# Two small rsqrts through ScalarE, the FFN's weight loads from another queue, and the transposes of the down projection streamed

## The chip, the cores and the metric

The kernel runs on all 8 NeuronCores of one Trainium2 chip. Every core runs the same program: it has half of one sequence's tokens (2048 rows) for its output and reads all 4096 rows of that sequence. Nothing is sent between cores. The metric is the device time, in microseconds, of the slowest core; lower is better.

## The reference

One transformer layer: pre-norm attention and a gated FFN whose activations and weights are fake-quantised.

```python
def _attn(x, w_qkv, w_fc, b_fc, gamma, beta):        # x: layernorm of the input
    qkv = einsum('bsd,ed->bse', x, w_qkv); q, k, v = split(qkv, 3)
    att = softmax(einsum('bqd,bkd->bqk', q, k) * scaling)
    y = einsum('bqk,bvd->bqd', att, v)               # k and v are separate sums
    h = x + einsum('bqd,ed->bqe', y, w_fc) + b_fc
    return (h - mean(h)) * rsqrt(var(h) + LN_EPS) * gamma + beta

def _act_quant(x):                                   # per row
    scale = 127.0 / clip(max(|x|), 1e-5)
    return clip(round(x * scale), -128, 127) / scale
def _weight_quant(w):                                # per matrix, three values
    scale = 1.0 / clip(mean(|w|), 1e-5)
    return clip(round(w * scale), -1, 1) / scale
def _ffn(x):
    g = silu(_act_quant(x) @ _weight_quant(w_gate).T)
    u = _act_quant(x) @ _weight_quant(w_up).T
    return _act_quant(g * u) @ _weight_quant(w_down).T

x = x + _attn(_layernorm(x), ...)
x = x + _ffn(_layernorm(x))
```

In the second einsum of the attention the sums over k and over v are independent, and a softmax row adds up to one, so the attention's result is the same row for every token: the column sum of v, times w_fc. The kernel computes it that way. The model width is 1024, the inner width 4096.

## The kernel before, in words

The program is written out by hand. `Builder.op` appends an instruction to one engine's list with the semaphore waits that go ahead of it, and each engine runs its list in order. `Builder.dma` appends a DMA to the list of the engine that issues it (`sync`, `scalar` or `gpsimd`); a wait of the DMA is a wait of that list. Every compute instruction of VectorE, ScalarE and GpSimd also waits for the one before it on its engine. All operations are recorded in one helper, so in the profile they all stand at line 35 and are told apart by their tiles.

The stages, in order of time:

1. **Statistics and weight means** (the loop over g from L354, `p0b_tiles_chunk`): layernorm statistics of 4096 rows, and the mean of |w| of the three FFN matrices. Here ScalarE already runs one Sqrt for four tiles (into r1c or mur), between DMAs of wstg that its list issues.
2. **Ternary weights** (`p0c_tiles`): the three matrices are read again, quantised and stored to HBM.
3. **Attention's row** (to L671): column sums, and the row broadcast into fcB.
4. **Epilogue of the attention** (the loop over qt from L673, 16 tiles of 128 rows): x1 = x + layernorm(h). VectorE adds fcB, reduces, computes the rsqrt of the variance with `emit_rsqrt` (L159 to L172: a first guess by integer arithmetic and three Newton steps, 13 instructions on 128x1, 12 of them after the guess), normalises; GpSimd does the gamma and beta products. Beside it `rt_emit` (L576) puts 4 of 64 "rt items" per tile into ScalarE's list: an item loads one or two DMA transposes of a ternary matrix into one of two slots in AR3, waits for them, and stores the slot to s_wg2t, s_wu2t (items 0 to 31, two transposes each) or s_wd2t (items 32 to 63, one transpose each). ScalarE computes nothing in this stage.
5. **q1** (the loop over tt from L747, 16 tiles): layernorm of x1, again with `emit_rsqrt`, per-row scale, rounding; the quantised rows go to s_xq1. ScalarE multiplies by the scale (Copy into ybuf1).
6. **FFN**, in four blocks k of 512 rows. `emit_gate_up(k)` (L848) goes over 8 chunks dc of 512 inner columns. A chunk loads 8 pieces of s_wg2t and 8 of s_wu2t, 128 KB each, into one of two weight buffers, and runs 4 row tiles with 8 gate and 8 up matmuls of 128x512 each, so 64; ScalarE takes each PSUM bank out (Silu, then Copy), VectorE multiplies and keeps the row maximum. `emit_quant2(k)` (L925) quantises the 512x4096 products on VectorE and ScalarE and stores them to s_xq2. `emit_xq2T(k)` (L971) loads them back with 32 DMA transposes. `emit_down(k)` (L981) goes over 32 slices ic: one load of 256 KB from s_wd2t into one of two buffers wdb, and 8 matmuls that add into all 8 PSUM banks; then VectorE adds x1 (loaded again) and GpSimd stores the output.

The order of the blocks is written at the end: gate_up(0), quant2(0), gate_up(1), quant2(1), down(0), gate_up(2), quant2(2), down(1), gate_up(3), quant2(3), down(2), down(3), each quant2 followed by its xq2T. In the list of SyncE stand, in that order, all loads of weights, the transposes and the loads of x1: while one of them waits, all behind it wait.

The FFN's weight load waits for the matmuls of the chunk that used the same buffer:

```python
prev_key = (k, dc - 2) if dc >= 2 else ((k - 1, 6 + dc) if k > 0 else None)
if prev_key is not None:
    wload_w.append(("tM", e_prev_wchunk.get(prev_key)))
lg = None
for ds in range(8):
    lg = b.dma("sync", f"qWG{wsl}",
```

Of the kernel before, what the change touches and what calls it, by code (L numbers as in the profile page):

```python
# [88 lines left out]
def build_program(nc):  # L89
# [69 lines left out]
    def emit_rsqrt(vcol, out, waits=()):  # L159
        vi = vcol.bitcast(I32)  # L160
        oi = out.bitcast(I32)
        t2c = svec[:, 29:30]
        b.op("vector", mk("tensor_scalar", oi, vi, -0.5, 1597463007.0, Alu.mult, Alu.add),
             inc="vV", waits=list(waits))
        ev = None
        for _ in range(3):
            b.op("vector", mk("scalar_tensor_tensor", t2c, out, 1.0, out,
                              Alu.mult, Alu.mult), inc="vV")
            b.op("vector", mk("tensor_mul", t2c, t2c, vcol), inc="vV")
            b.op("vector", mk("tensor_scalar", t2c, t2c, -0.5, 1.5, Alu.mult, Alu.add), inc="vV")  # L170
            ev = b.op("vector", mk("tensor_mul", out, out, t2c), inc="vV")
        return ev  # L172
# [18 lines left out]
    def bw(i):  # L191
        return [bank_gate[i]] if bank_gate[i] else []
# [480 lines left out]
    for qt in range(16):  # L673
        qslot = qt % 2
        xt = xstage[:, qslot * 1024:(qslot + 1) * 1024]
        xw = [("vV", e_cast_last)]
        if qt >= 2:
            xw.append(("vV", prev_ep[qt - 2]["x_done"]))
        ld_x = None
        for q2 in range(2):  # L680
            ld_x = b.dma("sync", f"qXT{qslot}",
                         mk("dma_start", out=xt[:, q2 * 512:(q2 + 1) * 512],
                            in_=x_hbm[qt * 128:(qt + 1) * 128, q2 * 512:(q2 + 1) * 512]),
                         waits=xw if q2 == 0 else ())
# [13 lines left out]
        b.op("vector", mk("tensor_single_scalar", svec[:, 10:11], svec[:, 8:9], 1.0 / D, Alu.mult), inc="vV")  # L698
        b.op("vector", mk("tensor_single_scalar", svec[:, 11:12], svec[:, 9:10], 1.0 / D, Alu.mult), inc="vV")
        b.op("vector", mk("scalar_tensor_tensor", svec[:, 12:13], svec[:, 10:11], 1.0,  # L700
                          svec[:, 10:11], Alu.mult, Alu.mult), inc="vV")
        b.op("vector", mk("tensor_sub", svec[:, 12:13], svec[:, 11:12], svec[:, 12:13]), inc="vV")
        b.op("vector", mk("tensor_single_scalar", svec[:, 12:13], svec[:, 12:13], LN_EPS, Alu.add), inc="vV")
        emit_rsqrt(svec[:, 12:13], svec[:, 14:15])
        ev_t2 = b.op("vector", mk("tensor_scalar", t2scr, hbuf, svec[:, 10:11], svec[:, 14:15],
                                  Alu.subtract, Alu.mult), inc="vV")
        t2b = AR4[:, 3072:4096]
        b.op("gpsimd", mk("tensor_mul", t2b, t2scr, gam_lo[:, :]), inc="gP",
             waits=[("vV", ev_t2)])
# [37 lines left out]
    for tt in range(16):  # L747
# [26 lines left out]
        emit_rsqrt(svec[:, 4:5], svec[:, 6:7])  # L774
# [73 lines left out]
    def emit_gate_up(k):  # L848
# [10 lines left out]
        for dc in range(8):  # L859
# [8 lines left out]
                wload_w.append(("tM", e_prev_wchunk.get(prev_key)))  # L868
            lg = None
            for ds in range(8):  # L870
                lg = b.dma("sync", f"qWG{wsl}",
                           mk("dma_start", out=wgb[wsl][:, ds * 512:(ds + 1) * 512],
                              in_=s_wg2t[ds * 128:(ds + 1) * 128, dc * 512:(dc + 1) * 512]),
                           waits=wload_w if ds == 0 else ())
            lu = None
            for ds in range(8):
                lu = b.dma("sync", f"qWU{wsl}",
                           mk("dma_start", out=wub[wsl][:, ds * 512:(ds + 1) * 512],
                              in_=s_wu2t[ds * 128:(ds + 1) * 128, dc * 512:(dc + 1) * 512]),
                           waits=wload_w if ds == 0 else ())  # L880
            for tl in range(4):
# [28 lines left out]
                bank_gate[bu] = ("sC", esu)  # L910
                pw = [("sC", esu)]
                if k >= 2 and dc == 0 and tl == 0:
                    pw.append(("tM", e_down_mm.get(k - 2)))
                ev_p = b.op("vector", mk("tensor_mul", prod_ap(k, tl, dc), sgs, uss),
                            inc="vV", waits=pw)
                e_prev_prod[0] = ev_p
# [4 lines left out]
                     inc="vV")  # L921
            e_prev_wchunk[(k, dc)] = last_mm
        e_gu_done[k] = last_mm

    def emit_quant2(k):  # L925
        last_v = None
        for tl in range(4):
# [11 lines left out]
            for sub in range(4):  # L939
# [6 lines left out]
                if KDBG:  # L946
# [19 lines left out]
            b.dma("gpsimd", "qGX2",  # L966
                  mk("dma_start", out=s_xq2[tt * 128:(tt + 1) * 128, :], in_=prod_tt(k, tl)),
                  waits=[("vV", last_v)])
        e_q2_done[k] = last_v

    def emit_xq2T(k):  # L971
        last = None
        w = [("qGX2", 16 * 4 * (k + 1))]
        for ic in range(32):
            last = b.dma("sync", f"qQ2T{k % 2}",
                         mk("dma_start", out=xq2T_ap(k, ic),
                            in_=s_xq2[k * 512:(k + 1) * 512, ic * 128:(ic + 1) * 128],
                            transpose=True), waits=w if ic < 2 else ())
        e_xq2T[k] = last

    def emit_down(k):  # L981
        e_wd = {}
        for ic in range(32):
            wsl = ic % 2
            w = [(f"qQ2T{k % 2}", e_xq2T[k])]
            if k == 0 and ic <= 1:
                w += e_rt_all
            if ic >= 2:
                w.append(("tM", e_wd[ic - 2]))
            elif k > 0:  # L990
                w.append(("tM", e_wd_prev.get(30 + ic)))
# [16 lines left out]
            e_wd[ic] = em
# [131 lines left out]
```

How the kernel before makes its waits and increments, by code:

```python
        def thunk(E):  # L61
            for s, v in waits:
                E.wait_ge(sems[s], v)
            ins = fn(E)
            if inc_pair is not None:
                ins.then_inc(sems[inc_pair[0]], inc_pair[1])
# [17 lines left out]
        def thunk(E):  # L84
            E.wait_ge(sems[sem], val)
```

## Time and profile before

| | us |
|---|---|
| median of 2 runs | 3873.57 (3868.57 to 3878.57) |
| the profiled execution's own time | 3847.12 |
| span of its slowest core, core 2 | 3845.6 |
| spans of the eight cores | 3814.2 to 3845.6 |
| TensorE busy in the span | 858.8 (22%) |
| VectorE busy | 1608.5 (42%) |
| ScalarE busy | 271.9 (7%) |
| GpSimd busy | 273.3 (7%) |

Times in the profile are from the span's start on core 2. Busy shares are means over stages with different limits, so a stage is read by itself: who is busy in it, and what ends the idle time of the others. "ACTq" and "SPq" rows are DMAs that ScalarE's and SyncE's lists issue; a row's time is that of issuing, not of the transfer. In a timeline row the square bracket tells how long the engine sat idle before it and what released it.

### The profile page before, as it was taken

The page shows a single profiled execution, that of the slowest core. Times are in us where ns is not written, and L with a number is a line of the kernel's source. Part 1 is how long each engine was busy: PE and PEld are TensorE (multiplying, and loading weights), DVE is VectorE, ACT ScalarE, POOL GpSimd, SP SyncE. Part 2 cuts the span into 40 slices and gives each one's busy share as a digit, 9 for nine tenths or more (in the row PEclk, how much of TensorE's full clock was granted, in tenths as well). Part 3 has the DMA queues.
Part 4 walks back from the last instruction along what each step waited for, and adds up shares of the span by engine and source line. Part 5 has one row for each costly group of instructions (what it writes and reads, how often), then busy time and mean ns, then how long its engine had stood idle before and what let it go on. Part 6 is the DMA issues. An engine that isn't in the chain of part 4 may idle for free.

```text
span 3845.6 us, 22277 instructions; the slowest of 8 cores (3814.2 to 3845.6 us)
## 1 busy us (share of the span) xinstructions
PE 858.8 (22%) x3809; PEld 432.0 (11%) x3852; DVE 1608.5 (42%) x3228; ACT 271.9 (7%) x346; POOL 273.3 (7%) x424
## 2 busy tenths in 40 slices
PE   1212110000000012000000380092056503590065
PEld 1212110000000000000000130041022201240022
DVE  4555533333233323444577638336602580138300
ACT  0000000000000000000000131031002210031000
POOL 1111110000000001333200000000000000000000
PEclk9999999999999995555555695596588856895599
DMA  4444444333633336876211330250136203540244
GB/s 120 131 131 138 125 157 128 102 98 98 126 102 95 97 82 142 189 176 159 71 41 41 107 110 22 77 164 23 52 104 173 67 32 96 150 127 22 71 132 126
DMA packets 487115, 404.26 MB, mean 105 GB/s; under 512 B 252481, under 2 KB 424513, under 8 KB 484930
## 3 DMA queue, kind: packets, MB, share of 16 engines
q10 hardware_dynamic: 235008, 176.23, 17.2%
q1 hardware_dynamic: 236034, 163.66, 16.2%
q0 software_dynamic: 15936, 62.93, 4.4%
q14 instruction: 99, 0.81, 0.1%
q8 instruction: 38, 0.62, 0.1%
HBM read 251.67 MB, written 96.47 MB: 91 GB/s over the span
## 4 chain that ended last, share of the span: by engine, by line
DVE 35%; DMA 24%; PE 16%; issue 8%; SPq 6%; ACTq 6%; POOL 3%; DVEq 2%; ACT 1%; POOLq 0%
DVE AR L35 17%; PE pb L35 16%; DVE p0scr L35 7%; SPq L35 6%; ACTq L35 6%; DVE svec L35 5%; DMA AR<-s_wd2t 4%; DMA wstg<-w_up 4%; DMA wstg<-w_down 4%; DMA wstg<-w_gate 3%; DMA s_x<-AR 3%; POOL AR L35 2%; DVE p0f L35 2%; DVEq L63 2%; DVE qi L35 1%
## 5 line engine op out<-in xcount | busy, mean ns | idle before, releaser
L35 PE MATMUL pb<-AR 128*128 128x512 bf16 (+1 forms) x3029 | 703.4, 389 | 1620.3 <-DMA AR<-s_wg2t 938.8
L35 PEld LDWEIGHTS pb<-AR 128*128 128x128 bf16 (+1 forms) x3072 | 305.0, 99 | 2019.2 <-issue 1706.0
L35 DVE TENSOR_TENSOR AR<-AR 128x1024 f16<-128x1024 f16 (+2 forms) x464 | 295.6, 637 | 461.4 <-ACT AR L35 349.8
L35 DVE TENSOR_SCALAR p0scr<-wstg,tcols 128x1024 bf16<-128x1024 f32 x192 | 144.6, 753 | 503.3 <-DMA wstg<-w_up 173.9
L35 DVE SCALAR_TENSOR_TENSOR AR<-pb,a2d,AR 128x512 f32<-128x512 f32 x32 | 24.0, 751 | 503.6 <-DMA AR<-s_x 482.8
L35 PE MATMUL pb<-ones_cf,xstage 128*128 128x1 f32 x512 | 113.4, 352 | 403.0 <-DVE xstage L35 403.0
L35 DVE SCALAR_TENSOR_TENSOR p0f<-wstg 128x512 f32<-128x512 f32 x192 | 132.9, 692 | 136.3 <-DMA wstg<-w_gate 40.8
L35 PEld LDWEIGHTS pb<-ones_cf,xstage 128*128 128x128 f32 x512 | 111.6, 331 | 404.7 <-issue 404.7
L35 DVE TENSOR_SCALAR AR<-AR 128x1024 f16<-128x1024 f16 x320 | 136.7, 427 | 34.3 <-DVE AR L35 0.5
L35 ACT ACTIVATE wstg<-wstg,s1c 128x1024 f32<-128x1024 f32 x16 | 18.4, 1147 | 1687.0 <-DVE a1u L35 1687.0
L35 DVE TENSOR_REDUCE svec<-AR 128x1 f32<-128x512 f16 (+1 forms) x160 | 126.8, 793 | 24.9 <-DMA AR<-s_x 7.5
L35 ACT ACTIVATE AR<-pb,a1g 128x512 f16<-128x512 f32 x128 | 87.9, 687 | 569.9 <-PE pb L35 562.1
L35 DVE SCALAR_TENSOR_TENSOR p0scr<-p0scr 128x1024 bf16<-128x1024 bf16 (+1 forms) x96 | 117.6, 1225 | 10.4 <-DVE p0scr L35 0.5
L35 POOL DMA_DIRECT2D s_xq<-AR x32 | 17.2, 536 | 1408.0 <-DVE svec L35 951.1
L35 PE MATMUL pb<-AR,colsum_cb 128*1 128x512 f16 x32 | 18.2, 619 | 420.9 <-DVE colsum_lo L35 377.4
L35 ACT ACTIVATE AR<-AR,s2c 128x1024 f16<-128x1024 f16 x64 | 73.5, 1148 | 454.4 <-DVE AR L35 269.7
L35 PE MATMUL pb<-rowt,ones_rf 1*128 1x1 f32 x6 | 1.7, 343 | 452.4 <-DVE rowt L35 452.4
L35 ACT ACTIVATE AR<-pb,a1u 128x512 f16<-128x512 f32 x128 | 88.0, 687 | 128.9 <-PE pb L35 128.5
L35 DVE SCALAR_TENSOR_TENSOR AR<-AR 128x1024 bf16<-128x1024 f32 (+2 forms) x64 | 78.8, 1232 | 7.1 <-DVE musq L35 0.5
L35 POOL TENSOR_TENSOR AR<-AR 128x1024 f32<-128x1024 f32 x32 | 67.8, 2119 | 180.9 <-DVE AR L35 178.6
L35 POOL TENSOR_TENSOR wacc<-wacc,svec 128x1 f32<-128x1 f32 x192 | 47.4, 247 | 430.3 <-DVE p0f L35 415.2
L35 DVE TENSOR_REDUCE musq<-AR 128x1 f32<-128x1024 f32 x32 | 39.0, 1220 | 91.6 <-DMA AR<-x_full 89.1
(106 smaller groups left out, 733.9 us busy)
## 6 DMA issues: line engine op xcount, KB each, us to landing
wstg<-w_gate ACTq DMA_DIRECT2D x256, 128.0 KB, 2.5
wstg<-w_up ACTq DMA_DIRECT2D x256, 128.0 KB, 2.6
wstg<-w_down ACTq DMA_DIRECT2D x256, 128.0 KB, 2.7
AR<-s_wg2t SPq DMA_DIRECT2D x256, 128.0 KB, 2.6
AR<-s_wu2t SPq DMA_DIRECT2D x256, 128.0 KB, 3.0
AR<-s_wd2t SPq DMA_DIRECT2D x128, 256.0 KB, 2.7
AR<-x_full POOLq DMA_DIRECT2D x64, 256.0 KB, 4.4
AR<-s_x SPq DMA_DIRECT2D x64, 256.0 KB, 3.6
```

The source lines that it names most:

```text
L35: return getattr(E, meth)(*args, **kw)
L63: E.wait_ge(sems[s], v)
```

## The change

Four things are changed.

- Both uses of `emit_rsqrt` (in the loops over qt and over tt) become: a reciprocal on VectorE, a Sqrt on ScalarE, and two Newton steps (8 instructions) on VectorE. The helper is removed.
- The loads of s_wg2t, s_wu2t and s_wd2t are issued by ScalarE's list in place of SyncE's. They stand at the same place in the program text: the loads of chunk dc ahead of the ScalarE operations of chunk dc, the loads of down(k) in down(k).
- `emit_xq2T` is gone. Each slice ic of down(k) issues its own DMA transpose on SyncE, into one of four buffers in AR3, and waits for the matmuls of slice ic-4.
- In quant2 each store of s_xq2 also waits for the store before it; and the first product of gate_up(k), k of 2 or more, waits for the stores of quant2(k-2) in place of the matmuls of down(k-2).

```diff
-        emit_rsqrt(svec[:, 12:13], svec[:, 14:15])
+        ev_r = b.op("vector", mk("reciprocal", svec[:, 13:14], svec[:, 12:13]), inc="vV")
+        es_s = b.op("scalar", mk("activation", svec[:, 14:15], svec[:, 13:14], Act.Sqrt),
+                    inc="sC", waits=[("vV", ev_r)])
+        first = True
+        for _ in range(2):
+            b.op("vector", mk("scalar_tensor_tensor", svec[:, 15:16], svec[:, 14:15], 1.0,
+                              svec[:, 14:15], Alu.mult, Alu.mult), inc="vV",
+                 waits=[("sC", es_s)] if first else ())
...
-                lg = b.dma("sync", f"qWG{wsl}",
+                lg = b.dma("scalar", f"qWG{wsl}",
...
-                lu = b.dma("sync", f"qWU{wsl}",
+                lu = b.dma("scalar", f"qWU{wsl}",
...
-                    pw.append(("tM", e_down_mm.get(k - 2)))
+                    pw.append(("qGX2", 16 * 4 * (k - 1)))
...
-    def emit_xq2T(k):
...
+    xqTb = [AR3[:, 6144 + s * 512:6656 + s * 512].bitcast(F16) for s in range(4)]
+    xqT_sem = ["qQ2T0", "qQ2T1", "qQT0", "qQT1"]
...
+            ts_ = ic % 4
+            tw = []
+            if ic == 0:
+                tw.append(("qGX2", 16 * 4 * (k + 1)))
+            if ic >= 4:
+                tw.append(("tM", e_wd[ic - 4]))
+            elif k > 0:
+                tw.append(("tM", e_wd_prev.get(28 + ic)))
+            ld_t = b.dma("sync", xqT_sem[ts_],
+                         mk("dma_start", out=xqTb[ts_],
+                            in_=s_xq2[k * 512:(k + 1) * 512, ic * 128:(ic + 1) * 128],
+                            transpose=True), waits=tw)
+            w = []
...
-            ld = b.dma("sync", f"qWD{wsl}",
+            ld = b.dma("scalar", f"qWD{wsl}",
```

What this does to the lists of the engines is seen at three places. First, ScalarE's list at the start of gate_up(0), before. AR2 holds the weight buffers and the evacuated tiles, pb0 to pb3 are PSUM banks, a1g marks the Silu and a1u the Copy:

```order
L35 ACTIVATE AR2<-pb0,a1g 128x512
L35 ACTIVATE AR2<-pb1,a1u 128x512
L35 ACTIVATE AR2<-pb2,a1g 128x512
L35 ACTIVATE AR2<-pb3,a1u 128x512
L35 ACTIVATE AR2<-pb0,a1g 128x512
```

and the same place now:

```order
L35 ACTIVATE wstg<-wstg,s1c 128x1024
L35 DMA AR2<-s_wg2t 128x512 x8
L35 DMA AR2<-s_wu2t 128x512 x8
L35 ACTIVATE AR2<-pb0,a1g 128x512
L35 ACTIVATE AR2<-pb1,a1u 128x512
L35 ACTIVATE AR2<-pb2,a1g 128x512
L35 ACTIVATE AR2<-pb3,a1u 128x512
L35 ACTIVATE AR2<-pb0,a1g 128x512
L35 ACTIVATE AR2<-pb1,a1u 128x512
L35 ACTIVATE AR2<-pb2,a1g 128x512
L35 ACTIVATE AR2<-pb3,a1u 128x512
L35 DMA AR2<-s_wg2t 128x512 x8
```

The 16 loads of a chunk now stand between the last evacuation of the chunk before and the first of their own chunk. Second, ScalarE's list at the start of the attention's epilogue, before (s_wd2 is the store of the last ternary tile, s_wg2 the source of the transposes):

```order
L35 DMA s_wd2<-p0scr 128x1024
L35 DMA_TRANSPOSE AR3<-s_wg2 128x1024 x2
L35 DMA s_wg2t<-AR3 128x2048
L35 DMA_TRANSPOSE AR3<-s_wg2 128x1024 x2
L35 DMA s_wg2t<-AR3 128x2048
```

and now:

```order
L35 DMA s_wd2<-p0scr 128x1024
L35 ACTIVATE svec<-svec 128x1
L35 DMA_TRANSPOSE AR3<-s_wg2 128x1024 x2
L35 DMA s_wg2t<-AR3 128x2048
L35 DMA_TRANSPOSE AR3<-s_wg2 128x1024 x2
L35 DMA s_wg2t<-AR3 128x2048
L35 DMA_TRANSPOSE AR3<-s_wg2 128x1024 x2
L35 DMA s_wg2t<-AR3 128x2048
L35 DMA_TRANSPOSE AR3<-s_wg2 128x1024 x2
L35 DMA s_wg2t<-AR3 128x2048
L35 ACTIVATE svec<-svec 128x1
```

One Sqrt of a tile (svec) has moved in ahead of every four rt items. Third, SyncE's list from the end of gate_up(1) to gate_up(2), before (AR1 takes the transposes of down, AR4 the rows of x1):

```order
L35 DMA AR2<-s_wu2t 128x512 x8
L35 DMA_TRANSPOSE AR1<-s_xq2 128x512 x32
L35 DMA AR2<-s_wd2t 128x1024 x32
L35 DMA AR4<-s_x1 128x512 x8
L35 DMA_TRANSPOSE AR2<-s_xq1 128x512 x8
L35 DMA AR2<-s_wg2t 128x512 x8
```

and now, from the start of the FFN:

```order
L35 DMA_TRANSPOSE AR2<-s_xq1 128x512 x16
L35 DMA_TRANSPOSE AR3<-s_xq2 128x512 x32
L35 DMA AR4<-s_x1 128x512 x8
L35 DMA_TRANSPOSE AR2<-s_xq1 128x512 x8
L35 DMA_TRANSPOSE AR3<-s_xq2 128x512 x32
```

SyncE keeps the transposes and x1; the 32 transposes of a block are now those of down(k) itself, one per slice.

## Rows read from the trace of the kernel before

**Rows 1.** The page: busy time of each engine.

```profile
PE 858.8 (22%) x3809; PEld 432.0 (11%) x3852; DVE 1608.5 (42%) x3228; ACT 271.9 (7%) x346; POOL 273.3 (7%) x424
```

**Rows 2.** Stretches: length, busy us by engine, TensorE clock, DMA share, GB/s.

```profile
1499.00:1888.00 389.00, 0.00 (x0) 0.00 (x0) 172.84 (x417) 0.00 (x0) 147.08 (x80) 0.50 0.67 161
2199.00:2295.00 96.00, 95.53 (x438) 43.50 (x445) 36.03 (x86) 38.81 (x57) 0.00 (x0) 1.00 0.44 132
2770.00:2810.00 40.00, 0.00 (x0) 0.00 (x0) 0.00 (x0) 0.00 (x0) 0.00 (x0) 0.50 0.45 101
2820.00:2890.00 70.00, 53.95 (x228) 22.27 (x226) 0.00 (x0) 0.00 (x0) 0.00 (x0) 0.98 0.36 105
2900.00:2904.00 4.00, 0.00 (x0) 0.00 (x0) 1.50 (x2) 0.00 (x0) 0.29 (x1) 0.50 1.20 301
```

**Rows 3.** Timeline of the statistics: start, length, engine, operation.

```profile
103.14 0.20 ACT L35 ACTIVATE r1c<-musq 128x4 f32<-128x4 f32 x1 [66.09 <-DVE musq L35]
103.22 9.02 ACTq L35 DMA_DIRECT2D wstg<-w_gate  x11
103.52 0.16 DVE L35 SCALAR_TENSOR_TENSOR sqs<-r1c 128x4 f32<-128x4 f32 x1 [0.52 <-ACT r1c L35]
```

**Rows 4.** Epilogue: transposes of items 4, 32 and 60; the fcB adds.

```profile
1499.19 2.83 ACTq L35 DMA_TRANSPOSE AR<-s_wg  x2
...
1703.14 1.46 ACTq L35 DMA_TRANSPOSE AR<-s_wd  x1
...
1830.38 1.23 ACTq L35 DMA_TRANSPOSE AR<-s_wd  x1
...
L35 DVE TENSOR_TENSOR AR<-AR,fcB x16: 1224/1226/2890, 1500.4 to 1864.8; 128x1024 f32<-128x1024 f32 x16
```

**Rows 5.** Timeline, SyncE's issues and TensorE at gate_up(0) and gate_up(1).

```profile
2198.76 3.64 SPq L35 DMA_DIRECT2D AR<-s_wg2t  x8
...
2498.13 3.84 SPq L35 DMA_DIRECT2D AR<-s_wg2t  x8
2502.07 3.70 SPq L35 DMA_DIRECT2D AR<-s_wu2t  x8
...
2521.67 4.59 SPq L35 DMA_DIRECT2D AR<-s_wg2t  x8
...
2505.11 3.57 PE L35 MATMUL pb<-AR 128*128 128x512 bf16 x8 [209.75 <-DMA AR<-s_wg2t]
2509.33 20.89 PE L35 MATMUL pb<-AR 128*128 128x512 bf16 x94 [0.65 <-DMA AR<-s_wu2t]
```

**Rows 6.** Timeline: last Copies of q1 and quant2(1); ends of quant2(0) and quant2(1).

```profile
2185.44 1.15 ACT L35 ACTIVATE wstg<-wstg,s1c 128x1024 f32<-128x1024 f32 x1 [17.56 <-DVE a1u L35]
...
2440.48 0.69 DVE L35 TENSOR_TENSOR AR<-AR 128x1024 f16<-128x1024 f16 x1
...
2749.75 1.15 ACT L35 ACTIVATE AR<-AR,s2c 128x1024 f16<-128x1024 f16 x1 [7.09 <-DVE AR L35]
...
2763.00 0.69 DVE L35 TENSOR_TENSOR AR<-AR 128x1024 f16<-128x1024 f16 x1
```

**Rows 7.** Timeline: transposes ahead of down(0), its first and last matmuls.

```profile
2768.45 41.54 SPq L35 DMA_TRANSPOSE AR<-s_xq  x32
...
2813.18 5.28 PE L35 MATMUL pb<-AR 128*128 128x512 f16 x16 [194.90 <-DMA AR<-s_wd2t]
...
2891.82 1.89 PE L35 MATMUL pb<-AR 128*128 128x512 f16 x8 [0.64 <-DMA AR<-s_wd2t]
```

**Rows 8.** DMA issues: size and median us to landing; last, s_wu2t's min/median/max.

```profile
AR<-s_wd2t SPq DMA_DIRECT2D x128, 256.0 KB, 2.7
AR<-s_x SPq DMA_DIRECT2D x64, 256.0 KB, 3.6
...
xstage<-x_full SPq DMA_DIRECT2D x32, 256.0 KB, 5.0
...
DMA to landing us min/median/max: 2.4/3.0/7.1
```

More of the change, by code:

```diff
@@ L157, in build_program @@
     svec = sb("svec", [P, 32], F32)
[L159 to L172, printed above, removed]
     wacc = sb("wacc", [P, 4], F32)
@@ L703, in build_program @@
         b.op("vector", mk("tensor_single_scalar", svec[:, 12:13], svec[:, 12:13], LN_EPS, Alu.add), inc="vV")
-        emit_rsqrt(svec[:, 12:13], svec[:, 14:15])
+        ev_r = b.op("vector", mk("reciprocal", svec[:, 13:14], svec[:, 12:13]), inc="vV")
[6 more added lines that the diff above has]
+                 waits=[("sC", es_s)] if first else ())
+            first = False
+            b.op("vector", mk("tensor_mul", svec[:, 15:16], svec[:, 15:16], svec[:, 12:13]), inc="vV")
+            b.op("vector", mk("tensor_scalar", svec[:, 15:16], svec[:, 15:16], -0.5, 1.5,
+                              Alu.mult, Alu.add), inc="vV")
+            b.op("vector", mk("tensor_mul", svec[:, 14:15], svec[:, 14:15], svec[:, 15:16]), inc="vV")
         ev_t2 = b.op("vector", mk("tensor_scalar", t2scr, hbuf, svec[:, 10:11], svec[:, 14:15],
@@ L773, in build_program @@
         b.op("vector", mk("tensor_single_scalar", svec[:, 4:5], svec[:, 4:5], LN_EPS, Alu.add), inc="vV")
-        emit_rsqrt(svec[:, 4:5], svec[:, 6:7])
+        ev_r = b.op("vector", mk("reciprocal", svec[:, 5:6], svec[:, 4:5]), inc="vV")
+        es_s = b.op("scalar", mk("activation", svec[:, 6:7], svec[:, 5:6], Act.Sqrt),
+                    inc="sC", waits=[("vV", ev_r)])
+        first = True
+        for _ in range(2):
+            b.op("vector", mk("scalar_tensor_tensor", svec[:, 7:8], svec[:, 6:7], 1.0,
+                              svec[:, 6:7], Alu.mult, Alu.mult), inc="vV",
+                 waits=[("sC", es_s)] if first else ())
+            first = False
+            b.op("vector", mk("tensor_mul", svec[:, 7:8], svec[:, 7:8], svec[:, 4:5]), inc="vV")
+            b.op("vector", mk("tensor_scalar", svec[:, 7:8], svec[:, 7:8], -0.5, 1.5,
+                              Alu.mult, Alu.add), inc="vV")
+            b.op("vector", mk("tensor_mul", svec[:, 6:7], svec[:, 6:7], svec[:, 7:8]), inc="vV")
         b.op("vector", mk("tensor_scalar", ln2s, xi, svec[:, 2:3], svec[:, 6:7],
@@ L923, in emit_gate_up @@
         e_gu_done[k] = last_mm
+    q2_st_prev = [None]
     def emit_quant2(k):
@@ L965, in emit_quant2 @@
                 last_v = b.op("vector", mk("tensor_add", srcp, g2b, g3b), inc="vV")
-            b.dma("gpsimd", "qGX2",
-                  mk("dma_start", out=s_xq2[tt * 128:(tt + 1) * 128, :], in_=prod_tt(k, tl)),
-                  waits=[("vV", last_v)])
-        e_q2_done[k] = last_v
-    def emit_xq2T(k):
[L972 to L979, printed above, removed]
+            sw_ = [("vV", last_v)]
+            if q2_st_prev[0] is not None:
+                sw_.append(("qGX2", q2_st_prev[0]))
+            q2_st_prev[0] = b.dma("gpsimd", "qGX2",
+                                  mk("dma_start", out=s_xq2[tt * 128:(tt + 1) * 128, :],
+                                     in_=prod_tt(k, tl)),
+                                  waits=sw_)
+        e_q2_done[k] = last_v
+    xqTb = [AR3[:, 6144 + s * 512:6656 + s * 512].bitcast(F16) for s in range(4)]
+    xqT_sem = ["qQ2T0", "qQ2T1", "qQT0", "qQT1"]
     def emit_down(k):
@@ L984, in emit_down @@
             wsl = ic % 2
-            w = [(f"qQ2T{k % 2}", e_xq2T[k])]
+            ts_ = ic % 4
[11 more added lines that the diff above has]
+            w = []
             if k == 0 and ic <= 1:
@@ L999, in emit_down @@
                     bank = tl * 2 + eh
-                    w0 = [(f"qWD{wsl}", ld)] + (bw(bank) if ic == 0 else [])
+                    w0 = [(f"qWD{wsl}", ld), (xqT_sem[ts_], ld_t)] + (bw(bank) if ic == 0 else [])
                     em = b.op("tensor",
                               mk("matmul", pb[bank][:, :],
-                                 xq2T_ap(k, ic)[:, tl * 128:(tl + 1) * 128],
+                                 xqTb[ts_][:, tl * 128:(tl + 1) * 128],
                                  wdb[wsl][:, eh * 512:(eh + 1) * 512],
@@ L1046, in build_program @@
     emit_quant2(0)
-    emit_xq2T(0)
     emit_xq1T(1)
@@ L1050, in build_program @@
     emit_quant2(1)
-    emit_xq2T(1)
     emit_down(0)
@@ L1055, in build_program @@
     emit_quant2(2)
-    emit_xq2T(2)
     emit_down(1)
@@ L1060, in build_program @@
     emit_quant2(3)
-    emit_xq2T(3)
     emit_down(2)
```

## The prediction

> **What bounds the kernel now.** I read the page's busy times first: no engine is busy half of the span (VectorE 42%, TensorE 22%, [rows 1]), so the kernel is a chain of stages, and each has to be read alone. The table of stretches gives that [rows 2]. In the epilogue of the attention VectorE is busy 173 of 389 us beside a DMA share of 0.67. In a running gate_up TensorE is busy 95.5 of 96 us at clock 1.00: there it is the bound, and seven chunks of 64 matmuls fill the 96 us, so a chunk takes 13.8 us, and a matmul 0.216 us at 2.4 GHz. Between quant2 and down nothing computes for 40 us: only transposes run. Then I read the timeline at the seams, since the change moves what stands in a list behind what.
>
> **Weight loads in ScalarE's list.** Before, the loads of chunk dc+1 are issued as soon as their buffer is free, one chunk ahead. Now 16 loads stand behind the last Copy of chunk dc, which waits for the last matmul of chunk dc. The question is whether an ACTIVATE that waits also holds the DMAs behind it. The trace says it does: a Sqrt that waited 66.09 us for VectorE starts at 103.14, and the first of 11 DMAs behind it is issued at 103.22, though their own waits had been over for long; it did not have to wait for the Sqrt's 0.20 us either [rows 3]. So the loads of a chunk start about 0.2 us after the last matmul T0 of the chunk before, and nothing of them is hidden.
>
> The chunk, step by step: the first s_wg2t load is issued at T0+0.2. From there to the first gate matmul it took 2505.11 - 2498.13 = 7.0 us, and from the first s_wu2t load to the first up matmul 2509.33 - 2502.07 = 7.3 [rows 5]. Issuing goes at 0.45 us each from ScalarE's list too (11 within 9.02 us, with waits among them [rows 3]); I keep SyncE's 3.84 us for 8. So gate begins at T0+7.2, up at T0+0.2+3.9+7.3 = T0+11.4. The 8 gate matmuls of the first tile fit in between. TensorE has then stood still for 7 us; in the gap behind down(0) its granted clock was 0.50 (1.2 GHz) at 2900, 6 us after the last matmul [rows 2, 7], and after a restart 8 matmuls took 3.57 us [rows 5]. I let the 8 up matmuls run at half clock too (3.4 us) and the other 48 at 2.4 GHz (10.4 us): the chunk ends at T0+25.2, against 13.8. If the clock is back for the up group, as in rows 5, it is 23.5; if s_wu2t lands as its slowest row (7.1 us for 3.0, [rows 8]), near 28.7. 28 chunks follow another one: 28 x 11.4 = **+319 us**.
>
> First chunks: in gate_up(0) the loads go out at 2185.5, behind the last Copy of q1 [rows 6], so chunk 0 ends at 2210.5; before, it was over at 2198.8, when SyncE could issue into its buffer [rows 5]: +11.7. In gate_up(1) the loads no longer stand behind the 40 transposes that wait for quant2(0): they go out behind quant2's last Copy, 14 us before quant2 ends (2763.7 - 2749.8, [rows 6]), the first tiles' matmuls are done by the end of quant2 at 2441.2, and the rest follows in some 9 us. Chunk 0 ends at 2450 and not at 2521.7 [rows 5, 6]: -71.5. In gate_up(2) and (3) the weights lie ready, but the x transposes still come behind x1 on SyncE, so only the 7.0 us of the s_wg2t load go: -7 each. Together **-74**.
>
> **Down.** Before, the 32 transposes take 41.5 us and nothing else runs [rows 2, 7]; then 32 slices take 2893.7 - 2813.2 = 80.5 us, 2.5 each, with 1.7 of matmul: two buffers of 256 KB whose load takes 2.7 us to land [rows 7, 8]. Now transposes run beside the slices, four buffers deep, so the wd load stays the bound; the transposes can only slow it. The nearest row with plain loads beside transposes is x_full in the epilogue, 5.0 us against 3.6 for the same size from s_x1 mostly without them [rows 8]. 1.4 us more per load and two buffers: +0.7, 3.2 us a slice, 102.4 us a block. The bounds are 2.5 (transposes free) and (80.5 + 41.5)/32 = 3.8 (nothing overlaps). Down(0) to (2) begin 14 us before the end of the quant2 ahead of them, first matmul 3.2 us after the load: they end 102.4 - 10.7 = 91.7 us after that quant2, where it was 2893.7 - 2763.7 = 130: -38 each. Down(3) follows down(2) as before, only slower: +22. Sum **-92**.
>
> The Trainium skill (DMA: Bandwidth & Descriptors, "Issuing engines are not separate DMA queues") speaks against this part: DMAs from ScalarE and SyncE run on the same 16 engines, and a second issuer saves only issue time. If transfers bounded it, down would take the sum of both. The trace agrees only half: the shares are 0.45 for the transposes alone and 0.36 in down [rows 2], 0.81 together, so there is room with longer landings.
>
> **The Sqrt in the epilogue.** Per tile 13 short instructions at a pitch of 0.27 us (3.5 us) become a reciprocal, the hop to ScalarE (VectorE idle 0.52 us there, [rows 3]) and 8 more: 2.9, so -0.6. But the Sqrt of tile n stands behind the four rt items of tile n-1. Four items with two transposes take (1703.14 - 1499.19)/28 x 4 = 29.1 us, four of the others 18.2 [rows 4]; a tile takes VectorE (1864.8 - 1500.4)/15 = 24.3 [rows 4]. For the first 8 steps the tile follows ScalarE: 8 x 4.9 = +39; for the other 7 it is 0.6 shorter: -4. Sum **+35**. Its bounds: +10 if the items run at the undisturbed pace of issue and landing, +50 if the stores of x1 collide more. In q1 ScalarE is free: 16 x 0.6 = **-10**. I add nothing for Sqrt and Copy alternating on ScalarE there. The longer wait of quant2's stores and the new wait of the first product are for things long past: 0.
>
> **Sum.** 319 - 74 - 92 + 35 - 10 = +178 us on the profiled 3847.1: 4025. The runs shown have a median of 3873.6, 26 above the profiled execution, so I forecast 3873.6 + 178 = **4052 us**, 4.6% slower. A measurement tells about 2% (77 us) from no change.
>
> **Rivals.**
> - *The list runs ahead* (faster). If an ACTIVATE waited beside the list and the DMAs behind it went out, chunks would stay at 13.8: 4052 - 319 = 3733. It decides at the last Copy of each chunk. Against it stand rows 3. The Trainium skill (Perfetto Trace Analysis, "DVE / Act Engine Instruction") has this very rule: such an instruction is pushed into a wait queue and the sequencer goes on before the semaphores are satisfied. Rows 3 contradict it for this program, whose waits stand ahead of the instruction. 4%.
> - *Every bound falls on the good side* (within 2%): clock back for every up group (28 x -1.7 = -48), slices at 2.5 (-90), epilogue at +10 (-25): 4052 - 163 = 3889. For it: the fast restart in rows 5 and the DMA share under 1. Against: three things at once. 10%.
> - *Down adds up* (still slower): 3.8 a slice, 4 x 19.6 = +78: 4130. For it: the shared engines; against: the shares of rows 2. 13%.
> - *The clock stays at 1.2 GHz through whole chunks*: 11.4 + 56 x 0.427 = 35.3 a chunk, +10.1 each for 29: 4345. For it: 7 us of idle in 25; against: rows 5, where 94 matmuls after the restart took 20.89 us, full speed. 3%.
> - The forecast: 70%.
>
> The range leaves out the far ends: 3945 (two of the good bounds) to 4180 (down adds up and slower landings). Faster by over 2%: 0.04, within 2%: 0.10, slower: 0.86.
>
> **What would show it.** In gate_up: ScalarE's list issues s_wg2t within 0.3 us of the last Copy's start, a chunk pitch near 25 us, TensorE idle about 7 us per chunk on s_wg2t and again on s_wu2t, clock well below 1.00. In the epilogue: VectorE idle on ScalarE's svec, about 5 us a tile, in tiles 1 to 8 only. In down: no stretch of bare transposes, a pitch near 3.2. I am wrong if loads of a chunk are issued before the chunk ahead is done, if the pitch is under 20, or if the time is made up in the seams.

## The result and the profile after

The changed kernel takes 3971.9 us (median of 11 runs, 3948.6 to 3991.1), the kernel before in the same session 3871.6 us. The ratio is 1.026, 95% interval 1.022 to 1.030: slower by 100 us, where 178 were forecast. The sign, the stages and their order came out as predicted; gate_up was priced too high, and down's gain too low. (One of the four executions of x10 below had one die slower than the other, and its time is left out.)

The page of the changed kernel gives the busy time of each engine:

```profile
PE 949.1 (24%) x3809; PEld 441.1 (11%) x3852; DVE 1586.8 (40%) x3100; ACT 278.4 (7%) x378; POOL 269.3 (7%) x424
```

Against [rows 1] VectorE lost 22 us of work and ScalarE gained 6.5, and the kernel is slower: it isn't slower by having more work. The count of matmuls is the same and their busy time is 90 us longer, with a lower granted clock in the stretches below.

Two rows of the waits of TensorE say where the time went (us in total, times, longest):

```profile
PE pb L35 <- DMA AR<-s_wg2t: 1065.7, 30, 713.2
PE pb L35 <- DMA AR<-s_wd2t: 506.4, 91, 135.3
```

Of the 30 waits for s_wg2t one is the whole time ahead of the FFN (713.2) and one the start of gate_up(1) behind quant2(0) (139.4); the other 28 are the chunks that follow another chunk, 213.1 us together, 7.6 each.

The stretches that answer to [rows 2] (length, busy us by engine, TensorE clock, DMA share, GB/s): epilogue, seven chunks of gate_up(0), quant2(1), down(0).

```profile
1520.00:1925.00 405.00, 0.00 (x0) 0.00 (x0) 158.38 (x350) 3.24 (x16) 143.15 (x78) 0.50 0.71 158
2251.00:2426.00 175.00, 114.85 (x438) 46.66 (x447) 35.58 (x84) 38.47 (x56) 0.00 (x0) 0.80 0.32 84
2754.00:2883.00 129.00, 0.00 (x0) 0.00 (x0) 103.19 (x189) 17.99 (x16) 1.59 (x3) 0.50 0.06 25
2885.00:2987.00 102.00, 71.18 (x256) 26.07 (x256) 9.25 (x16) 0.00 (x0) 0.53 (x1) 0.91 0.66 155
```

The same seven chunks took 96 us at clock 1.00 before and take 175 at 0.80. The bare transposes of 40 us are gone: down(0) starts at 2885, 11 us before quant2(1) ends. The third row is one that I had not asked for of the kernel before: 129 us in which TensorE does nothing and the DMA engines are used to 0.06. It comes back below.

How a chunk starts, ScalarE's list at the end of chunk 0 of gate_up(0):

```profile
2249.68 0.69 ACT L35 ACTIVATE AR<-pb,a1g 128x512 f16<-128x512 f32 x1 [1.09 <-PE pb L35]
2251.36 0.69 ACT L35 ACTIVATE AR<-pb,a1u 128x512 f16<-128x512 f32 x1 [0.98 <-PE pb L35]
2251.48 3.71 ACTq L35 DMA_DIRECT2D AR<-s_wg2t  x8
2255.33 3.72 ACTq L35 DMA_DIRECT2D AR<-s_wu2t  x8
```

The last Copy waits 0.98 us for its matmul, and the first load goes out 0.12 us after the Copy's start, not one chunk earlier. TensorE then, three chunks:

```profile
2260.74 16.16 PE L35 MATMUL pb<-AR 128*128 128x512 bf16 x63 [9.54 <-DMA AR<-s_wg2t]
2284.13 3.57 PE L35 MATMUL pb<-AR 128*128 128x512 bf16 x8 [7.23 <-DMA AR<-s_wg2t]
2288.31 11.97 PE L35 MATMUL pb<-AR 128*128 128x512 bf16 x52 [0.61 <-DMA AR<-s_wu2t]
...
2308.45 3.57 PE L35 MATMUL pb<-AR 128*128 128x512 bf16 x8 [7.53 <-DMA AR<-s_wg2t]
2313.35 13.54 PE L35 MATMUL pb<-AR 128*128 128x512 bf16 x54 [1.33 <-ACT AR L35]
```

It stands still for 7.2 to 9.5 us at each chunk; the first 8 matmuls then take 3.57 us (0.446 each: 1.2 GHz), and 52 up to the end 11.97 (0.230 each: nearly all at 2.4). The pitch from one last matmul to the next is 22.7 to 26.0 us over the 28 chunks, mean 24.3, where it was 13.8.

The stages side by side, in us of the profiled executions. "Stage" is cut at events that both kernels have; the predicted column is that of the forecast's terms.

| stage | before | after | measured | predicted |
|---|---|---|---|---|
| start to the first fcB add (untouched) | 1500.4 | 1520.9 | +20.5 | 0 |
| epilogue, first to last fcB add | 364.4 | 393.8 | +29.4 | +35 |
| last fcB add to q1's last Copy | 320.6 | 309.8 | -10.8 | -10 |
| gate_up(0), from that Copy | 109.9 | 202.1 | +92.2 | +91.5 |
| end of quant2(0) to end of gate_up(1) | 177.1 | 177.7 | +0.6 | +8.3 |
| down's end to gate_up's end, (2) and (3) | 282.8 | 407.6 | +124.8 | +145.6 |
| end of quant2 to down's end, (0) and (1) | 265.6 | 179.4 | -86.2 | -76 |
| end of quant2(3) to end of down(3) | 219.1 | 184.9 | -34.2 | -16 |
| tail | 23.4 | 22.9 | -0.5 | 0 |

They add up to +136 us, of which +115 lie in stages that the change touches.

### The profile page after: what moved, and what is told of

Read it like the earlier page. It is cut to its first block, busy times and chain, and to the rows that moved or that the text cites. A ratio compares the mean times of both kernels' runs of the same rounds, so it can differ in the third digit from the quotient of the medians.

```text
span 3981.7 us, 23180 instructions; the slowest of 8 cores (3911.9 to 3981.7 us)
## 1 busy us (share of the span) xinstructions
PE 949.1 (24%) x3809; PEld 441.1 (11%) x3852; DVE 1586.8 (40%) x3100; ACT 278.4 (7%) x378; POOL 269.3 (7%) x424
## 4 chain that ended last, share of the span: by engine, by line
DMA 30%; DVE 29%; PE 17%; ACTq 11%; issue 8%; POOL 2%; DVEq 1%; ACT 1%; SPq 1%; POOLq 0%
PE pb L35 17%; DVE AR L35 14%; ACTq L35 11%; DVE p0scr L35 7%; DMA AR<-s_wd2t 5%; DMA wstg<-w_down 4%; DMA wstg<-w_up 4%; DMA wstg<-w_gate 4%; DVE svec L35 3%; DMA AR<-s_wg 2%; DMA AR<-s_wu 2%; DVE p0f L35 2%; DMA AR<-s_wu2t 1%; DMA AR<-s_wg2t 1%; POOL AR L35 1%
## 5 line engine op out<-in xcount | busy, mean ns | idle before, releaser
L35 PE MATMUL pb<-AR 128*128 128x512 bf16 (+1 forms) x3029 | 794.5, 414 | 1645.5 <-DMA AR<-s_wg2t 1065.7
L35 PEld LDWEIGHTS pb<-AR 128*128 128x128 bf16 (+1 forms) x3072 | 314.0, 104 | 2126.3 <-issue 1837.4
```

## The experiments

Eleven kernels ran. x1 to x8 take the change apart or test what binds down; x9 to x11 were made after x8 had shown something that no term of the forecast had in it.

A ratio is to the kernel before in the same session. In the sessions that one took 3852 to 3876 us, so a difference of two medians from different sessions is good to some 20 us. The slowest core also carries what no edit touches: from the start to the first fcB add the cores of one execution take 1475 to 1536 us (x11). So I give the FFN by itself too where it decides something: from q1's last Copy to the last matmul, the mean of the eight cores of a profiled execution. It is 1624.5 us in the kernel before and 1709.1 in the changed one.

**x1, one chunk ahead.** The changed kernel, with the order of the program text alone altered: the loads of chunk dc+1 stand ahead of the ScalarE operations of chunk dc.

```diff
+        load_chunk(0)
         for dc in range(8):
+            if dc < 7:
+                load_chunk(dc + 1)
+            lg, lu = chunk_ld[dc]
```

> The changed kernel, with the loads of chunk dc+1 written ahead of the ScalarE operations of chunk dc; all loads still come from ScalarE's list. Theory (a waiting ACTIVATE holds the DMAs behind it, and nothing else is wrong with that list): the chunk pitch falls from 24.0 us to 14 to 16.5 (ScalarE issues for 7.5 us of each chunk and evacuates in the rest), 28 chunks, so about 3972 - 28 x 8.7 = 3730 us, and faster than the kernel before. Rival (loads issued by ScalarE are slow or are in the way of the evacuations wherever they stand): the pitch stays above 20 and the time above 3870.

Measured: 3736.8 us, ratio 0.968 (0.962 to 0.975). Same engine, same loads, same waits for the same buffers; only what stands ahead of them in the list differs, and 235 us go (197 in the FFN by itself). ScalarE's list and TensorE in gate_up(0) of x1:

```profile
2227.88 0.69 ACT L35 ACTIVATE AR<-pb,a1u 128x512 f16<-128x512 f32 x1 [0.73 <-PE pb L35]
2227.95 3.69 ACTq L35 DMA_DIRECT2D AR<-s_wg2t  x8
2231.73 3.75 ACTq L35 DMA_DIRECT2D AR<-s_wu2t  x8
2235.70 0.69 ACT L35 ACTIVATE AR<-pb,a1g 128x512 f16<-128x512 f32 x1 [7.12 <-issue]
...
2236.53 13.97 PE L35 MATMUL pb<-AR 128*128 128x512 bf16 x64 [1.89 <-ACT AR L35]
2253.28 13.97 PE L35 MATMUL pb<-AR 128*128 128x512 bf16 x64 [2.78 <-ACT AR L35]
2269.15 13.97 PE L35 MATMUL pb<-AR 128*128 128x512 bf16 x64 [1.89 <-ACT AR L35]
```

The wait for s_wg2t is gone. A second, smaller one stands in its place: ScalarE spends 7.5 us on issuing 16 loads, and in that time the Silu that would free a bank isn't run ([7.12 <-issue]). TensorE runs four groups of 8 matmuls ahead into the four banks and then waits 1.9 us for ScalarE. The pitch is 15.9 us in most chunks, up to 20.5 in a few, and 13.4 in the last of each block, behind which no loads stand: 16.2 in the mean, not 13.8.

**x2, gate_up's loads back on SyncE.**

```diff
-                lg = b.dma("scalar", f"qWG{wsl}",
+                lg = b.dma("sync", f"qWG{wsl}",
...
-                lu = b.dma("scalar", f"qWU{wsl}",
+                lu = b.dma("sync", f"qWU{wsl}",
```

> The changed kernel, with the s_wg2t and s_wu2t loads back in SyncE's list; s_wd2t stays with ScalarE, the streamed transposes and the Sqrt stay. Theory: pitch 13.8 again, 28 x 10.2 = 286 us less, 12 more at the first chunk of gate_up(0), and the seams gained by the change are kept: about 3972 - 290 = 3680 us, ratio to before 0.95. Rival (the streamed transposes or the Sqrt cost a good part of the loss): over 3800.

Measured: 3681.5 us, ratio 0.950 (0.946 to 0.953), on the expected number. The pitch is 13.8 us again, and gate_up(2) and (3) take 113.0 and 112.3 us from first to last matmul (before 117.2 and 112.4). So the loads on ScalarE cost 290 us (285 in the FFN) and the rest of the change is a gain. x1 stands 55 us above x2, and 88 in the FFN: ScalarE's own issuing makes 28 chunks by 2.4 us, 67, and the rest lies at the first chunks of the blocks.

**x3, the same from the other side.** The kernel before, with only these loads on ScalarE's list.

> The kernel before, with only the s_wg2t and s_wu2t loads moved to ScalarE's list. Theory: 28 x 10.2 + 12 - 3 x 7 = +277 us, 4150. Rival (the pitch of 24 comes from transposes or wd loads of the same change in the shared queues): under 4000.

Measured: 4131.8 us, ratio 1.067 (1.062 to 1.072): +256 us on the kernel before of that session. The cost doesn't need the rest of the change. It is 34 us less than in it by the medians and 11 less in the FFN (274 for 285), so most of the 34 is not of this edit.

**x4 and x5, the Sqrt.** x4 is the changed kernel with the old VectorE chain in both loops, x5 the kernel before with the new one.

> The changed kernel with the integer guess and three Newton steps back in both loops. Theory: the epilogue of the attention (first to last fcB add) is back at 364 us from 394, q1 is 11 us longer: 18 us less in all, about 3954, and VectorE no longer waits on ScalarE's svec. Rival (the Sqrt's hop costs nothing, the 29 us came from slower transposes): the epilogue stays at 394.

> The kernel before with only the Sqrt change (one Sqrt on ScalarE ahead of one VectorE reciprocal instead of the VectorE chain, in both loops); all loads stay where they were. Theory: in the epilogue ScalarE's Sqrt stands behind its rt evacuations and their wait, the x16 fcB adds then span about 385 us (372 with the old chain, 382 and 386 in the two runs with the new one), +13 us, up to +29; in q1 the stretch from the last fcB add to the last Copy falls by 11 us. Sum +2 to +18 us on the kernel before, about 3880. Rival: ScalarE's table must be loaded anew at each change between Sqrt and Copy, 32 times or more, and the kernel is over 3920 us.

Measured: x4 3949.7 us, ratio 1.021 (1.015 to 1.026), 22 us under the changed kernel (18 were expected), with intervals that overlap; x5 3859.6 us, ratio 0.999 (0.996 to 1.002), which is -17 to +9 us, where +2 to +18 were expected. On the whole kernel neither run resolves what the Sqrt is worth. Its two halves can be seen in the traces. The row of the fcB adds in x5 (min/median/max ns, first and last start):

```profile
L35 DVE TENSOR_TENSOR AR<-AR,fcB x16: 1225/1226/2903, 1529.1 to 1904.8; 128x1024 f32<-128x1024 f32 x16
```

and in the changed kernel:

```profile
L35 DVE TENSOR_TENSOR AR<-AR,fcB x16: 1224/1226/1226, 1520.9 to 1914.7; 128x1024 f32<-128x1024 f32 x16
```

The 16 adds span 375.7 and 393.8 us, where they span 364.4 before [rows 4]. One core is a poor measure of this. As a mean of the eight cores, the span is 367.9 to 370.6 us in the six profiled executions with the old chain in the epilogue, and 382.3 to 393.3 in the seven with the Sqrt; the means are 369 and 389. So the Sqrt costs 20 us in the epilogue, and the +29 of the first pair is more than its share. In q1, from the last add to the last Copy, the same means are 320.7 to 321.0 us with the old chain and 309.4 to 311.4 with the Sqrt: 10 us gained. A cost of 10 us is left, too small for the medians to show. The rival of a table load at each change between Sqrt and Copy is out: this row of the changed kernel, from ScalarE's groups, has two loads in all, beside 32 Sqrt.

```profile
L35 ACT ACT_TABLE_LOAD x2 | 2.6, 1283 | 45.5 <-DVE musq L35 36.1 <-PE pb L35 9.4
```

**x6, what binds a slice of down.** x2 with four buffers for s_wd2t in place of two.

```diff
-            wsl = ic % 2
+            wsl = ic % 4
...
-            if ic >= 2:
-                w.append(("tM", e_wd[ic - 2]))
+            if ic >= 4:
+                w.append(("tM", e_wd[ic - 4]))
```

> x2_gu_loads_sync (gate_up's loads back on SyncE, down's on ScalarE) with four buffers of down's weights in place of two. Theory: a slice of down is bound by the landing time of its load, which with two buffers starts only when the slice before last is done; with four it is hidden, a slice falls from about 3.0 us to 2.0 to 2.3, and the kernel from 3681 to 3570 to 3600 us. Rival: the DMA engines that all queues share are the bound (s_wd2t beside the transposes of xq), the slice stays at 2.8 us or more and the kernel over 3650.

Measured: 3564.0 us, ratio 0.923 (0.920 to 0.926), 117 us under x2 and a little under what was expected. Down(0) as a stretch, of x2:

```profile
2736.00:2829.00 93.00, 71.11 (x256) 25.95 (x255) 8.86 (x16) 0.00 (x0) 0.53 (x1) 0.91 0.60 147
```

and of x6:

```profile
2725.00:2791.00 66.00, 62.65 (x256) 24.86 (x255) 8.40 (x15) 0.00 (x0) 0.53 (x1) 0.97 0.89 204
```

A slice falls from 2.91 to 2.06 us, though the median landing time of s_wd2t has risen from 2.9 to 3.9: more loads are on their way at once. The DMA engines took 204 GB/s at a share of 0.89. So at 0.60 they were not the bound; the time from the freed buffer to the landed load was. TensorE is now busy 1.96 us of the 2.06, so a slice has little left to give, whatever the DMA engines could still do. x6 and x2 ran in different sessions; in the FFN by itself the gain is 101 us (1424.5 to 1323.2).

**x7, x6 with the old chain in the epilogue.**

> x6_sync_4wd with the old VectorE chain in the epilogue alone (q1 keeps the Sqrt). Theory: the x16 fcB adds span 372 us again, so the kernel is 10 to 29 us faster than x6_sync_4wd. Rival: the Sqrt costs nothing in the epilogue, within 5 us of x6_sync_4wd.

Measured: 3544.2 us, ratio 0.916 (0.911 to 0.921); 20 us under x6, inside what was expected, with overlapping intervals. The span of the fcB adds is 22 us shorter in the mean of the eight cores (392.7 to 370.6).

**x8, every large load on SyncE.** It was meant to show that ScalarE as a second issuer helps down.

```diff
-            ld = b.dma("scalar", f"qWD{wsl}",
+            ld = b.dma("sync", f"qWD{wsl}",
```

> x2_gu_loads_sync with down's weight loads on SyncE too, so that every large load is on SyncE. Theory: what binds down is the landing time with two buffers, and its first slices wait for SyncE's transposes of xq as in the kernel before; so down goes back to 130 us a block or a little more from about 91, +92 to +150 us in all, 3775 to 3830 us. Rival: down's gain in the changed kernel came from something else than ScalarE's list being free, and this stays within 2% of x2_gu_loads_sync (3681).

Measured: 3416.2 us, ratio 0.886 (0.881 to 0.890). I expected 92 to 150 us more than x2, and it is 265 less. The two timelines at the start of down(0), first x2:

```profile
2732.48 1.15 ACT L35 ACTIVATE AR<-AR,s2c 128x1024 f16<-128x1024 f16 x1 [7.09 <-DVE AR L35]
2732.61 65.66 ACTq L35 DMA_DIRECT2D AR<-s_wd2t  x23
2735.74 6.55 PE L35 MATMUL pb<-AR 128*128 128x512 f16 x16 [135.45 <-DMA AR<-s_wd2t]
```

and x8:

```profile
2575.75 0.45 SPq L35 DMA_DIRECT2D AR<-s_wd2t  x1
2576.25 1.12 SPq L35 DMA_TRANSPOSE AR<-s_xq  x1
2577.53 0.47 SPq L35 DMA_DIRECT2D AR<-s_wd2t  x1
...
2593.25 0.69 ACT L35 ACTIVATE AR<-pb,a1u 128x512 f16<-128x512 f32 x1 [0.98 <-PE pb L35]
2594.08 3.82 PE L35 MATMUL pb<-AR 128*128 128x512 f16 x13 [0.34 <-ACT AR L35]
2596.05 0.32 SPq L35 DMA_DIRECT2D AR<-s_wd2t  x1
2596.42 1.98 SPq L35 DMA_TRANSPOSE AR<-s_xq  x1
2597.05 1.15 ACT L35 ACTIVATE AR<-AR,s2c 128x1024 f16<-128x1024 f16 x1 [3.11 <-DVE a2d L35]
```

(a1u marks the last Copy of gate_up(1), s2c the Copies of quant2(1), and f16 matmuls are down.) In x2 the loads of down(0) stand in ScalarE's list behind all 16 Copies of quant2(1), and TensorE idles 135 us. In x8 they wait for nothing but their buffers: the first two went out at 2575.75 and 2577.53, during gate_up(1), and down(0) starts without a pause behind the last matmul of gate_up(1), beside quant2(1), which needs only VectorE and ScalarE. (Its first three matmuls, from 2592.93, stand in the bf16 row ahead of the one shown, since a row of a timeline takes in what follows at once; the fourth waits for that last Copy to free its bank. The 2.6 us in the expectation of x9 are a misreading of this.) Nothing in down(0) depends on quant2(1): it reads what quant2(0) wrote. It was the order of a list alone that held it, in the changed kernel as in x2. In the kernel before, SyncE's list held it too, behind the 32 transposes of the next block, which do need quant2(1) [rows 7]. The change removed that head of the line by moving the transposes into down, and in the same edit set up another one on ScalarE.

**x9, the test of that.** The changed kernel with down's loads alone back on SyncE: gate_up's stay where the change put them.

> The change with down's loads alone back on SyncE (gate_up's stay on ScalarE). x8_all_sync is 265 us faster than x2_gu_loads_sync, from which it differs in that same step, and in its trace down(0) starts 2.6 us after gate_up(1)'s last Copy, beside quant2(1), while in x2 and in the changed kernel its first loads stand in ScalarE's list behind the Copies of quant2(1). Theory: this head of the list costs the changed kernel as much, one down of about 90 us for each of down(0), down(1) and down(2), so the time falls from 3972 to about 3705 us (3680 to 3740), and down(0) runs inside quant2(1). Rival: the gain needs gate_up's loads on SyncE too (on ScalarE they stand behind the same Copies), and this kernel stays over 3850.

Measured: 3704.6 us, ratio 0.962 (0.958 to 0.966); expected was about 3705. Down(0) in x9 as a stretch shows VectorE busy 72 of 91 us beside it, where it was 9 of 102:

```profile
2735.00:2826.00 91.00, 67.08 (x253) 25.00 (x253) 71.70 (x136) 12.80 (x12) 1.07 (x2) 0.96 0.66 159
```

With it the four places for the two sets of loads are complete, and the two costs add:

| median us | down's loads on ScalarE | on SyncE | difference |
|---|---|---|---|
| gate_up's loads on ScalarE | 3971.9 (the change) | 3704.6 (x9) | -267 |
| gate_up's loads on SyncE | 3681.5 (x2) | 3416.2 (x8) | -265 |
| difference | -290 | -288 | |

That they agree within 2 us is chance, given the sessions, but in the FFN by itself they agree within 7: down's loads -241 and -248 (1709.1 to 1468.3, 1424.5 to 1176.6), gate_up's -285 and -292.

The kernel before, 3866 us in the session of x8, has all loads on SyncE like x8; what x8 has beyond it is the transposes one per slice, with four buffers, the two changed waits, which no run has apart, and the Sqrt, which costs about 10. So that part of the change is worth some 450 us (448 in the FFN), and the two moves onto ScalarE take away 556. No run keeps the 32 transposes together and only moves them behind down's loads, so how much of the 450 is the order and how much the streaming is open.

**x10 and x11, what is left in the seams.** x10 is x8 with the four buffers of x6 and the old chain in the epilogue. x11 is x10 with one more edit:

```diff
-                ld = b.dma("sync", f"qX1{slot}",
+                ld = b.dma("scalar", f"qX1{slot}",
```

> x8_all_sync with four buffers of down's weights and the old VectorE chain in the epilogue. Theory: four buffers took 117 us off x2_gu_loads_sync, some 29 us a block, but here down(0) to down(2) are hidden beside quant2, so only down(3) and what of down(2) shows is paid for: 30 to 45 us, and the old chain another 10 to 25 us, so 3416 falls to about 3365 us (3345 to 3380). Rival: the down blocks are not hidden, all four still pay, and it falls below 3320.

> x10_all_sync_4wd with the s_x loads behind each down on ScalarE's list in place of SyncE's. In x8_all_sync SyncE stood 62 us in these loads (they wait for VectorE to free a buffer) and then took 13.0 us for eight transposes and 7.5 us for the loads of gate_up(2). Theory: with SyncE free, transposes and weights of gate_up(2) and (3) are there when VectorE has freed the banks, 20 to 25 us earlier each, 40 to 50 us in all, about 3320 us. Rival: VectorE's freeing of the banks is what ends last, and it stays within 15 us of x10_all_sync_4wd.

Measured: x10 3369.1 us, ratio 0.875 (0.869 to 0.881): 47 us under x8, near the 3365 expected, and far from the rival's 3320. The four buffers gave less than the 30 to 45 us expected, 20 in the FFN (1176.6 to 1156.8), and the old chain as much, 20 in the epilogue (389.3 to 369.7). Down(0) to (2) lie beside quant2 and don't pay. x11: 3362.8 us, ratio 0.872 (0.866 to 0.878), 6 us under x10 with overlapping intervals. By the whole time the expectation of 3320 failed, and the number is the one that the rival named. The FFN by itself tells more: 1156.8 to 1121.0, 36 us, and no core of x11 comes near one of x10 (1127.5 at most, 1154.9 at least). SyncE's list in x10, behind down(0):

```profile
2650.06 88.94 SPq L35 DMA_DIRECT2D AR<-s_x  x6
2739.16 13.35 SPq L35 DMA_TRANSPOSE AR<-s_xq  x8
2752.61 4.04 SPq L35 DMA_DIRECT2D AR<-s_wg2t  x8
```

and in x11:

```profile
2633.92 10.25 SPq L35 DMA_TRANSPOSE AR<-s_xq  x8
2644.27 5.75 SPq L35 DMA_DIRECT2D AR<-s_wg2t  x8
...
2717.08 3.33 DVE L35 SCALAR_TENSOR_TENSOR AR<-pb,a2d,AR 128x512 f32<-128x512 f32 x4
2718.35 4.04 PE L35 MATMUL pb<-AR 128*128 128x512 bf16 x9 [78.88 <-DVE AR L35]
```

From the last Copy of quant2(1) to the first matmul of gate_up(2) it is now 15.7 us (2718.4 - 2702.7), where x10 has 39.0 (on all cores 15.3 to 15.7, and 38.5 to 41.8). TensorE now waits for VectorE, which empties down's banks, and not for a transfer: the rival was right on what ends last now. The two seams give 49 us in the mean of the cores; 8 of them go again in gate_up(2) and (3) and 5.5 in down(2) and (3), which leaves the 36. Why these got longer is open, and so is why so little of the 36 shows in the time of the slowest core; the stages ahead of the FFN vary by more than that. x11 has the lowest time of this study, 13% under the kernel before.

## Why the prediction was right, and where it was off

**The list rule** (rival: the list runs ahead, 4%). The step stands: a waiting ACTIVATE holds the DMAs behind it. Rows 3 said so in the first stage, the rows above say so at each chunk (0.12 us behind the Copy), and x1 shows it as a cause: the same loads, on the same engine, ahead of the same operations in the list, and the time falls by 235 us. The rule of the Trainium skill (Perfetto Trace Analysis, "DVE / Act Engine Instruction"), by which the sequencer goes on before the semaphores are satisfied, would have given 3733 us. Measured are 3972. The rule is on an instruction that carries its waits; in this program each wait is an instruction of its own in the list (`wait_ge`, EVENT_SEMAPHORE in the trace), which holds all behind it. So the measurement shows that the rule can't be carried over to such a program, and not that it is wrong where the waits are in the instruction: no run here has that.

**The chunk** (term: 28 x 11.4 = +319). Right in mechanism, too high in size: 24.3 us a chunk and not 25.2, so 28 x 10.5 = +294. The step that failed is "I let the 8 up matmuls run at half clock too". The idle came as written (7.6 us for 7) and so did the 3.57 us of the gate group, but of the 8 up matmuls only 2 in the mean, and none in 12 of the 28 chunks, ran at 1.2 GHz. I had named that case, at 23.5, and took the slower one. The 0.45 us for an issue from ScalarE's list, which "11 within 9.02 us" [rows 3] did not show, came out at 0.46.

**First chunks** (term: -74). gate_up's stages come to +217.6 us in all; less 294 for the pitch, -76 are left.

**Down** (term: -92, measured -120). The step that failed is "3.2 us a slice". Down(0) to (3) take 102.0, 99.1, 90.8 and 92.5 us, 3.0 a slice, where it was 80.5, 85.7, 78.3 and 77.2, 2.5 a slice: +63 us in all for the +88 that 0.7 a slice makes. The seams make up the rest, -183 for -180. The reason for the 0.7 holds for a small part only: I had raised the landing time by 1.4 us, as x_full's beside the transposes of the epilogue, and the median rose from 2.7 to 3.0 only. That is 0.15 a slice over two buffers. About half of the rise (3.00 for 2.51) is matmul time: 2.20 us a slice over the four blocks, where it was 1.96, at a granted clock of 0.91 in down(0), where the stretch of rows 2 has 0.98. The other half is idle time. x6 shows that the two buffers are what binds a slice. The rule of the Trainium skill (DMA: Bandwidth & Descriptors, "Issuing engines are not separate DMA queues"), that DMAs of both issuers run on the same 16 engines, set no bound here: their share in down(0) is 0.66, as weighed, and x6 brings it to 0.89.

**The epilogue** (term: +35). +29 in the pair of profiles, but +23 as a mean of the eight cores (368.8 to 391.7): here the forecast was nearer than its step deserved. The mechanism is the one forecast: on all cores the first eight steps follow ScalarE's items, 28.4 us each, and the last seven don't, 23.5. What failed is the base: the 24.3 us that a tile was said to take before are a mean over all 15 steps, and in the kernel before the first eight take 25.5 and the last seven 23.5. So it is 8 x 2.9 = +23 and 0, for the +39 and -4 of the sum. q1: -10.8 for -10.

**The sum.** -25 on the chunks, -2 on the first chunks, -28 on down, -6 on the epilogue, -2 on q1 and the tail: 178 became 115, and 20 us came from the stages ahead of the change, which are equal in both kernels. On medians it is +100. The errors on the chunks, on down and on the epilogue all lie on one side, so none cancelled another. 3972 lies inside 3945 to 4180, near its lower end. Over the eight cores the FFN alone is +85, for the 153 forecast.

**What the forecast didn't see.** It priced what the change did and not what it left lying. In its terms for down I wrote "Down(0) to (2) begin 14 us before the end of the quant2 ahead of them", took the list order for given, and never asked why down(0) should wait for quant2(1) at all. The stretch of 129 us with TensorE at 0 and a DMA share of 0.06 is there in the kernel before as well, at the same place between gate_up(1) and the end of quant2(1), and the row of down(0)'s first matmul in [rows 7] has 194.90 us of idle ahead of it:

```profile
2622.00:2749.00 127.00, 0.00 (x0) 0.00 (x0) 101.72 (x187) 17.21 (x15) 1.59 (x3) 0.50 0.06 25
```

It doesn't touch the forecast's number. But the same wrong assumption made the expectation of x8 wrong by 360 to 410 us, in sign too: I looked at which queue the transposes would hold up, and not at what the loads had been waiting for.

## What to carry to other kernels

Where each wait is an instruction of its own, a DMA that is issued from a compute engine's list starts when everything ahead of it in that list has had its semaphores, so loads go on an engine whose list has nothing ahead of them that is later than their own buffer, or are written ahead of it; moving the same 512 loads by one chunk was worth 235 us. For each transfer ask what it truly depends on and what it stands behind; where the two differ, that difference is the price, and a large idle stretch of TensorE with idle DMA engines is where to look for it. And an edit that takes away one head of the line should be searched for the one that it sets up, by running its parts alone: here a part worth 450 us lay under two worth -290 and -267.

## What the runs showed of the hardware

- Issuing costs the engine that issues: 16 DMAs of 128 KB kept ScalarE from its next ACTIVATE for 7.12 us, 0.46 us each (x1). With ScalarE evacuating PSUM that became a wait of TensorE of 1.9 us or more a chunk, 2.4 us of pitch in the mean.
- A longer landing time need not mean a slower stage. From x2 to x6 the median landing of s_wd2t rose from 2.9 to 3.9 us and down became 29% shorter, at 204 GB/s for 147.
- After 7 us of idle 8 matmuls ran at 1.2 GHz (3.57 us), and those behind them mostly at 2.4. Stretches of the same matmuls had mean clocks of 0.80 with such gaps, and 1.00 in the kernel before without [rows 2].
- Sqrt and Copy took turns on ScalarE 16 times in q1 without a table load; the whole kernel has two, of 1.28 us each.
- Two costs of the same list added: in the FFN 241 and 248 us for down's loads, 285 and 292 for gate_up's, whichever place the other set had.
